# The V product of the attention stages moved from the norm stage into the head loop, its bias made a matmul, and the doubling of the query parts moved to VectorE

### What does this kernel compute?

```python
x = x + _L2_attn_b_ref(_layernorm(x, axis=-1), L2_attn_b_wq, ..., L2_attn_b_wv, L2_attn_b_bq, L2_attn_b_bk, L2_attn_b_bv, ...)
# per head: q, k, v = x @ w + b; softmax(q @ k.T / sqrt(8)) @ v; then the output projection
```

### What does the change do?

In the three sublayers above, V is no longer formed in the norm block. The head loop's prologue forms it, one PSUM bank of four tiles (`values`) after each four maximum passes of head 0, in the banks of the scores; where there is a bias, a matmul of a row of ones by the bias row starts the bank, and ScalarE evicts each bank with a plain copy. The doubled second and third query parts, two ScalarE operations at the head loop's start before, are made on VectorE at the end of the norm block, so the stores wait for the copied rows alone. In L3a V stays in the norm block, evicted after its last matmul, and the stores of the parts are issued by ScalarE and not by GpSimd.

```diff
--- before.py
+++ after.py
@@ -85,9 +85,8 @@
 
 
 
-
-    def __init__(self, rows, rest, jobs, Vt, Wv, bv=None, turned=None, task=None):
-        self.rows, self.rest, self.jobs, self.turned, self.Vt, self.Wv, self.bv, self.task = rows, rest, jobs, turned, Vt, Wv, bv, task
+    def __init__(self, rows, rest, jobs, turned=None, Vt=None, Wv=None, task=None):
+        self.rows, self.rest, self.jobs, self.turned, self.Vt, self.Wv, self.task = rows, rest, jobs, turned, Vt, Wv, task
 
 
 def residual_and_norm(g, pairs=None, bias=None, first=False, jobs=(), jobs_ready=None, tables_in=None, heads=None, router=None):
...
@@ -264,10 +263,10 @@
                         ins.then_inc(fwd_ready, 1)
                 for c in range(1, NC if jobs else 0):
                     project_chunk(c)
-                for i in range(NT if heads is not None else 0):
-                    ins = pe.matmul(v_banks[i // TPC][:, tile(i % TPC)], nT[:, tile(i)], heads.Wv, start=True, stop=True)
-                    if i % TPC == TPC - 1:
-                        ins.then_inc(v_ready, 1)
+                if heads is not None and heads.Wv is not None:
+                    for i in range(NT):
+                        ins = pe.matmul(v_banks[i // TPC][:, tile(i % TPC)], nT[:, tile(i)], heads.Wv, start=True, stop=True)
+                    ins.then_inc(v_ready, 1)
                 for c in range(1, NC if router is not None else 0):
                     score_chunk(c)
 
...
@@ -352,11 +351,10 @@
                         less_second(dve, ITEMS - 2)
                         less_first(dve, ITEMS - 1)
                         less_second(dve, ITEMS - 1)
-                    for c in range(NC if heads is not None and heads.bv is not None else 0):
-                        dve.wait_ge(v_ready, c + 1)
-                        b = heads.bv.rearrange("p (h d) -> p h d", d=DH).unsqueeze(1).to_broadcast([P, TPC, HEADS, DH])
-                        dve.tensor_tensor(heads.Vt[:, c * TPC:(c + 1) * TPC, :, 0:DH],
-                                          v_banks[c][:].rearrange("p (t h d) -> p t h d", t=TPC, d=DH), b, ALU.add).then_inc(v_done, 1)
+                    if heads is not None:
+                        for n, t in enumerate(heads.rows.twice):
+                            dve.wait_ge((second_done, third_done)[n], ITEMS - 1)
+                            dve.tensor_scalar(t[:], parts[0][n + 1][:], 2.0, None, ALU.mult).then_inc(two_done, 1)
                     if router is not None:
                         dve.wait_ge(router[2], 16)
                         dve.wait_ge(logits_ready, NC)
...
@@ -391,11 +389,6 @@
                 elif heads is not None:
                     for n in range(ITEMS):
                         third_part(n)
-                if heads is not None and not heads.rows.doubled:
-                    pool.wait_ge(first_done, ITEMS)
-                    pool.wait_ge(second_done, ITEMS)
-                    pool.wait_ge(third_done, ITEMS)
-                    heads.rows.store(g, pool)
 
             @block.scalar
             def _(act):
...
@@ -456,10 +449,15 @@
                         act.wait_ge(second_done, ITEMS)
                         heads.rows.copy_queries(act, 1)
                         heads.rows.copy_keys(act, 1)
-                    for c in range(NC if heads is not None and heads.bv is None else 0):
-                        act.wait_ge(v_ready, c + 1)
-                        act.activation(heads.Vt[:, c * TPC:(c + 1) * TPC, :, 0:DH],
-                                       v_banks[c][:].rearrange("p (t h d) -> p t h d", t=TPC, d=DH), ACT.Identity).then_inc(v_done, 1)
+                    if heads is not None and heads.Wv is not None:
+                        act.wait_ge(v_ready, 1)
+                        for c in range(NC):
+                            act.activation(heads.Vt[:, c * TPC:(c + 1) * TPC, :, 0:DH],
+                                           v_banks[c][:].rearrange("p (t h d) -> p t h d", t=TPC, d=DH), ACT.Identity).then_inc(v_done, 1)
+                    if heads is not None and not heads.rows.doubled:
+                        act.wait_ge(first_done, ITEMS)
+                        act.wait_ge(third_done, ITEMS)
+                        heads.rows.store(g, act)
 
             @block.sync
             def _(sp):
...
@@ -993,6 +991,7 @@
                 if causal:
                     pool.memset(Vz[:], 0.0).then_inc(v_cleared, 1)
                     pool.wait_ge(v_cleared, 1)
+                    pool.wait_ge(v_done, NC)
                     for i, j in enumerate(SECOND):
                         pool.tensor_copy(Vz[:, i * HEADS:(i + 1) * HEADS, SECOND_AT:], Vt[:, j]).then_inc(v_placed, 1)
                 ch = Chain(pool, m_split)
...
@@ -1077,8 +1076,24 @@
                         if diag:
                             pe.matmul(mps[x % 2][:, w - P:w], g.ident_bf[:], g.mask_q[:], start=False, stop=True).then_inc(mx_ready, 1)
 
+                def values(c):
+
+                    bank = sps[c % SB]
+                    if c == 0:
+                        pe.wait_ge(weights, 16)
+                    if c >= SB:
+                        pe.wait_ge(v_done, c - SB + 1)
+                    if bv is not None:
+                        pe.matmul(bank[:].rearrange("p (t d) -> p t d", d=D), g.W["ones_row"], bv[0:1, :].unsqueeze(1).to_broadcast([1, TPC, D]),
+                                  start=True, stop=False, skip_group_check=True)
+                    for k in range(TPC):
+                        ins = pe.matmul(bank[:, tile(k)], g.nT[:, tile(c * TPC + k)], Wv, start=bv is None, stop=True, skip_group_check=True)
+                    ins.then_inc(v_ready, 1)
+
                 def turn_max(h):
                     e = turned(h)
+                    if h == 0:
+                        pe.wait_ge(v_done, NC)
                     pe.wait_ge(m_split, 5 * (h + 1))
                     if e >= SB:
                         pe.wait_ge(ex_done, e - SB + 1)
...
@@ -1124,6 +1140,8 @@
                 while x < U + FIRST // 2:
                     max_pass([x])
                     x += 1
+                    if x % 4 == 0 and x // 4 <= NC:
+                        values(x // 4 - 1)
                 turn_max(0)
                 while x < U + FIRST:
                     max_pass([x])
...
@@ -1168,12 +1186,13 @@
                         act.wait_ge(o_out[h % 2], STORED * (h // 2))
                     act.activation(osb[h % 2][:], ops[:], ACT.Identity).then_inc(o_copied, 1)
 
-                for n, t in enumerate(rows.twice):
-                    act.activation(t[:], rows.q[n + 1][:], ACT.Identity, scale=2.0).then_inc(doubled, 1)
-
-                act.wait_ge(doubled, len(rows.twice))
+
                 act.wait_ge(rows_in[0], SIX_COPIED)
                 rows.store(g, act)
+                for c in range(NC):
+                    act.wait_ge(v_ready, c + 1)
+                    act.activation(Vt[:, c * TPC:(c + 1) * TPC, :, 0:DH], sps[c % SB][:].rearrange("p (t h d) -> p t h d", t=TPC, d=DH),
+                                   ACT.Identity).then_inc(v_done, 1)
                 copy_max(0)
                 act.wait_ge(ex_done, 1)
                 act.dma_start(qs[0][TWICE:SUM_ROWS, :], mT[0][:]).then_inc(m_in[0], 16)
...
@@ -1244,9 +1263,9 @@
             qT = inner.enter_context(g.nc.sbuf_tensor("L2b_qT", [P, T], F32))
             kT = inner.enter_context(g.nc.sbuf_tensor("L2b_kT", [P, T], F32))
             residual_and_norm(g, *g.pending, jobs_ready=ready, heads=Heads(rows, (qT, kT), [
-                Job(qT, [(W["L2b_wq"], g.nT)], W["L2b_bq"]), Job(kT, [(W["L2b_wk"], g.nT)], W["L2b_bk"])], Vt, W["L2b_wv"], W["L2b_bv"]))
+                Job(qT, [(W["L2b_wq"], g.nT)], W["L2b_bq"]), Job(kT, [(W["L2b_wk"], g.nT)], W["L2b_bk"])], Vt=Vt))
         attnT = mem.enter_context(g.nc.sbuf_tensor("L2b_attnT", [P, T], F32))
-        head_loop(g, Vt, attnT, rows, causal=False)
+        head_loop(g, Vt, W["L2b_wv"], W["L2b_bv"], ready, attnT, rows, causal=False)
         residual_and_norm(g, [(attnT, W["L2b_wo"])], W["L2b_bo"], router=(W["L2f_gw"], W["L2f_gb"], g.loaded["L2f"]))
 
 
...
```

More of the change, by code:

```diff
@@ L116, in residual_and_norm @@
         logits_ready, logits_done = st.sem("logits_ready"), st.sem("logits_done")
-        turned, first_done, first_less, second_done, second_less, third_done, v_ready, v_done, ones_done = (st.sem(n) for n in (
-            "turned", "first_done", "first_less", "second_done", "second_less", "third_done", "v_ready", "v_done", "ones_done"))
+        turned, first_done, first_less, second_done, second_less, third_done, two_done, v_ready, v_done, ones_done = (st.sem(n) for n in (
+            "turned", "first_done", "first_less", "second_done", "second_less", "third_done", "two_done", "v_ready", "v_done", "ones_done"))
         ITEMS = 2 * NC
@@ L909, with head_loop @@
 SIX_COPIED = 16 * 12
-def head_loop(g, Vt, attnT, rows, causal):
+def head_loop(g, Vt, Wv, bv, weights, attnT, rows, causal):
     nc = g.nc
```

(12 more changed lines are left out.)

### What did one profiled run look like?

The page is one execution under the profiler, slowest core; times in us unless marked ns, Lnnn a source line. Parts: engine busy times, 40 slices in busy tenths (PEclk is TensorE's granted clock), DMA queues, the critical chain, the costliest instruction groups (busy, mean ns, idle before and its releaser), DMA issues. The chain is left out here.

```text
span 5087.8 us, 65699 instructions
## 1 busy us (share of the span) xinstructions
PE 4452.6 (88%) x22349; PEld 1646.7 (32%) x22401; DVE 3267.4 (64%) x4703; ACT 2650.9 (52%) x4952; POOL 950.7 (19%) x943
## 2 busy tenths in 40 slices
PE   6978998895299999877999997689869899999799
PEld 3432222442133333332222223455544412222244
DVE  5365664436865656657888873438953488888433
ACT  2335666335224444433888884344423458888633
POOL 0010000000038787300000000238930000000000
PEclk8988999897599999987999998789979979999999
DMA  1011110000000000001000000210000010000000
GB/s 64 21 60 41 39 36 21 17 17 0 8 1 5 3 3 5 6 10 61 23 27 27 27 12 1 73 49 1 1 9 17 14 67 26 26 26 26 3 21 21
DMA packets 43962, 116.68 MB, mean 23 GB/s; under 512 B 14359, under 2 KB 15503, under 8 KB 42895
## 3 DMA queue, kind: packets, MB, share of 16 engines
q1 hardware_dynamic: 36195, 95.18, 5.7%
q10 hardware_dynamic: 4044, 13.36, 0.7%
q0 software_dynamic: 3424, 4.34, 0.3%
HBM read 85.73 MB, written 16.78 MB: 20 GB/s over the span
## 5 line engine op out<-in xcount | busy, mean ns | idle before, releaser
L1218 DVE TENSOR_REDUCE 34_heads_mx<-34_heads_mps 128x1 f32<-128x1024 f32 x512 | 603.9, 1220 | 69.6 <-PE 34_heads_mps L1070 68.6
L1218 DVE TENSOR_REDUCE 57_heads_mx<-57_heads_mps 128x1 f32<-128x1024 f32 x512 | 604.0, 1220 | 68.6 <-PE 57_heads_mps L1070 67.5
L1188 ACT ACTIVATE 57_heads_p<-57_heads_sps 128x512 f32<-128x512 f32 x1024 | 552.8, 596 | 113.9 <-PE 57_heads_sps L1095 110.2
L1188 ACT ACTIVATE 34_heads_p<-34_heads_sps 128x512 f32<-128x512 f32 x1024 | 552.8, 596 | 113.9 <-PE 34_heads_sps L1095 110.1
L2218 ACT ACTIVATE 24_latent_heads_p<-24_latent_heads_ring 128x512 f32<-128x512 f32 x512 | 277.2, 594 | 378.9 <-PE 24_latent_heads_ring L2137 378.9
L1218 DVE TENSOR_REDUCE 8_heads_mx<-8_heads_mps 128x1 f32<-128x1024 f32 (+7 forms) x384 | 333.7, 909 | 163.4 <-PE 8_heads_mps L1078 110.1
L2241 DVE TENSOR_REDUCE 24_latent_heads_mx<-24_latent_heads_ring 128x1 f32<-128x512 f32 x512 | 323.1, 685 | 170.1 <-PE 24_latent_heads_ring L2117 170.1
L1188 ACT ACTIVATE 8_heads_p<-8_heads_sps 128x512 f32<-128x512 f32 (+3 forms) x640 | 307.2, 533 | 175.8 <-PE 8_heads_sps L1098 149.5
L1095 PE MATMUL 34_heads_sps<-32_head_rows_qs,32_head_rows_ks 123*128 123x512 bf16 x1024 | 311.1, 386 | 8.2 <-ACT 34_heads_p L1188 4.9
L1095 PE MATMUL 57_heads_sps<-53_head_rows_qs,53_head_rows_ks 123*128 123x512 bf16 x1024 | 311.3, 386 | 7.8 <-ACT 57_heads_p L1188 4.9
L2133 PE MATMUL 24_latent_heads_ring<-24_latent_heads_qc,20_mla_mem_keys 64*128 64x512 f32 x1024 | 272.8, 609 | 3.4 <-DMA 21_mla_loop_mem_mrow<-24_latent_heads_mT 3.4
(11 more groups left out here) (1129 smaller groups left out, 7416.9 us busy)
## 6 DMA issues: line engine op xcount, KB each, us to landing
39_hale_masks_qs<-scratch_q_parts SPq DMA_DIRECT2D x45, 96.0 KB
39_hale_masks_ks<-scratch_k_parts SPq DMA_DIRECT2D x45, 96.0 KB
4_experts_wbuf<-in_L0f_experts SPq DMA_DIRECT2D x8, 514.0 KB, 3.5
11_experts_wbuf<-in_L0f_experts SPq DMA_DIRECT2D x8, 514.0 KB, 3.6
52_experts_wbuf<-in_L3f_experts SPq DMA_DIRECT2D x8, 514.0 KB, 3.5
60_experts_wbuf<-in_L3f_experts SPq DMA_DIRECT2D x8, 514.0 KB, 3.5
5_head_rows_qs<-scratch_q_parts SPq DMA_DIRECT2D x47, 64.0 KB
5_head_rows_ks<-scratch_k_parts SPq DMA_DIRECT2D x47, 64.0 KB
```

What stands on the lines that cost most here:

```text
L1188: act.activation(pslot[x % PS][:, 0:CW - off], sps[e % SB][:, 0:CW - off], ACT.Exp, scale=SCALE / 2).then_inc(ex_done, 1)
L1218: dve.tensor_reduce(mx[h % 2][:, i, half:half + 1], mps[x % 2][:, 0:w], AX.X, ALU.max).then_inc(mx_taken, 1)
```

### How fast was the old version?

| | |
|---|---|
| time, median of 3 runs | 5091.41 us (5089.84 to 5093.76) |
| the profiled execution's own time | 5089.84 us |
| its span | 5087.8 us |
| TensorE busy | 4452.6 us (88%) |
| VectorE busy | 3267.4 us (64%) |
| ScalarE busy | 2650.9 us (52%) |
| GpSimd busy | 950.7 us (19%) |

### What did the forecast say?

In head 0's prologue, VectorE reduces without pause and TensorE at half clock has little idle time: 30 us added, 9 and 1 given back, 5091 + 20 = 5111; weighed against 5095 if the clock rises, 5104 us, range 5086 to 5114.

### Faster or slower?

New time over old: 1.0058, so slower.

The changed kernel takes 5119.82 us (median of 5 runs, 5115.11 to 5129.97) against 5091.41 us (5087.52 to 5094.57): ratio 1.0058, interval 1.0043 to 1.0073, that is 28 us slower.

A forecast was written before the change was run, and what follows sets the result against it.

The forecast's parts named there:

- That V was free in the norm block, in the shadow of a DMA: At the attention stages' start the first maximum pass waits for a DMA, so taking V out of the norm stage frees nothing.
- The stall at half clock: V in head 0's prologue: 3.6 us per bank with bias, some 0.5 hidden; about 12, 12 and 6 us, 30 added.
- The clock: Dense V work in head 0's prologue may bring the clock to 1.00: about +4 us, 5095; a part of this gain expected.
- The sum at half clock: Whole kernel if the clock stays at half: 5091 + 20 = 5111 us.
- What is given back: Up to 3 us less wait before the first scores in each stage, 9 us, and about 1 us by earlier stores.
- The local stage: Fourth stage using the helper: stores only move from GpSimd to ScalarE, counted as nothing.

### Why the change made the kernel slower, and where the prediction failed

The main cause is the place of V. Formed between the maximum passes of head 0, it takes TensorE's time in a phase that has little to spare: in the plain and the filtered stage VectorE reduces without a pause and TensorE, at half clock, is busy 33.4 of 38.8 us. The three maxima phases grew by 35.6 us together. With V put back into the norm block, its bias added by VectorE as before, and the doublings and stores left as changed, the kernel took 5089.2 us instead of 5119.8, the same as before the change (ratio 0.9994, interval 0.9984 to 1.0003).

- **That V was free in the norm block, in the shadow of a DMA: right.** The first maximum pass waited for a DMA before and after; TensorE's idle time ahead of it only grew, from 7.28 to 10.75 us in the plain stage.
- **The stall at half clock: right in kind, too small.** I forecast 12, 12 and 6 us in the rotary, plain and filtered stage; the phases grew by 13.6, 15.0 and 7.0. A bank of V (four tiles) with its bias took TensorE 4.0 us and not 3.6, and in the two stages bound by VectorE about 0.25 us of a bank was hidden, not 0.5 (16.0 us of TensorE's time gave 15.0; 8.0 gave 7.0). In the rotary stage 0.6 us of a bank was hidden. That is 5.6 us more than the 30 forecast. Without the bias matmuls the rotary and the plain phase fell by 8.6 and 8.0 us and the kernel to 5102.8: the stall is worth TensorE's time, whatever it computes.
- **The clock: this step failed.** The sum at half clock was 5111 us; I then took 7 us off, to 5104 with a range up to 5114, since dense f32 work might bring the clock to 1.00. In none of the three prologues did it: 0.50 over the whole of each. In a run with matmuls on TensorE ahead of the first pass whose results nobody reads, the filtered stage's prologue began at 1.00 and was back at 0.50 within some 5 us, the rotary stage's had a mean of 0.90 in its first 4.2 us and 0.50 behind them, the plain stage's was at 0.50 from its start, and the time stayed at 5117.3. A row that shows the clock at 1.00 in uninterrupted projections says nothing of a phase of paused passes with bursts of V in it. With V as one piece of 16 us behind the maxima, half of it the bias product of one row, the clock stayed at half as well; only the piece without a bias (filtered stage) saw it rise, after about 5 us. The Trainium skill ("TensorE: Matmul & The Clock Gate", what's actually happening) puts the clock down to how busy TensorE has been; the trace agrees for the idle stretch of 10.75 us ahead of the plain stage's prologue, at whose end the clock is 0.50, while for the maxima phase, busy 33.4 of 38.8 us and yet at 0.50, busy time as the profile counts it does not explain the clock.
- **What is given back: over-counted.** I allowed 9 us for shorter DMA waits before the first scores and 1 for earlier stores; it was 3.4 and 3.0 us in the plain and the filtered stage and nothing in the rotary one, where the wait stayed 6.9 us: 6.4 us in all and not 10.
- **The local stage: missed.** I counted nothing for the stores' move from GpSimd to ScalarE; the stretch from the last cast to the head loop shrank from 17.2 to 12.2 us, and with only the stores back on GpSimd it was 17.2 us again. This is the one step that missed in the kernel's favour.

The sum of these is 35.6 - 6.4 - 5.0 = 24 us, and 28 were measured. Of the 16 us between the 5104 forecast and the 5119.8 measured, the clock is thus 7, the stall's size 5.6 and what is given back 3.6, less 5.0 for the local stage. The other 4 us are not settled. They may not hang on V's place at all: with V put back the local stage's 5 us should have shown as a gain, and the kernel came out only 2 us below before (though the interval reaches to 8 us). In code that the change leaves alone the traces differ as well: the rotary sublayer's norm block, the first that the change touches, opens at 306.7 us before and between 308.6 and 309.6 us in the six other traces; and behind the rotary stage's maxima phase, executions of the same code took 513.9 and 519.3 us, with a granted clock of 0.97 and 0.95.

Moving V into the wait behind the maxima instead did not help (5120.5 us): the reductions ran at their old pace, but V's 16 us at half clock outlasted a wait of 7, and in the plain and the filtered stage TensorE was free for V only 3.9 us after the transposed maxima.

### What carries over to other kernels?

Before work is moved into another phase, price it at the clock that the phase shows, not at the one where it stood, and subtract from it only TensorE's real pauses there: here 4.0 us per bank against some 0.25 to 0.6. Work that lies in the shadow of a DMA is free already, and moving it gains nothing there. The bias, added by VectorE in the eviction before (0.68 us a bank, with the eviction), cost TensorE 2.0 us a bank as a matmul of one row, and doubled what V took of it.

### What did the runs show of the hardware?

- A product of a 1-row f32 operand over 512 columns took TensorE 2.0 us at half clock, as long as four 128-row f32 products of 128 columns: the single row saved nothing.
- The maximum passes (48 rows; 2.17 us for two units and 0.19 us of pause) ran for 38.8 us at a granted clock of 0.50 without a rise in the plain and the filtered stage before the change, and where they began at 1.00, in the filtered stage of one run, the clock fell within some 5 us.
- The same code took 513.9 us in one execution and 519.3 in another, TensorE being busy 452.3 and 458.7 us at a granted clock of 0.97 and 0.95.
- The local stage's norm block, with its last stores issued by GpSimd, let the next block open 13 us after the last issue (13.0 and 13.1 us in two kernels); with ScalarE as issuer it was 1.5 us (3258.70 to 3260.24), although ScalarE needed 9 us to issue the six.
